# Attention and feed-forward kernel on eight cores: another order of work in the first column quarter

**Profiler page.** How to read it: one execution, slowest core, us unless ns; L and a number is a source line. 1 busy time by engine, 2 the same in 40 slices (tenths; PEclk the granted TensorE clock), 3 DMA queues, 4 the chain that set the end, 5 groups by cost and what they waited for, 6 DMA issues and landing times.

```text
span 394.3 us, 5314 instructions; the slowest of 8 cores (370.4 to 394.3 us)
## 1 busy us (share of the span) xinstructions
PE 359.1 (91%) x2120; PEld 226.2 (57%) x2120; DVE 295.6 (75%) x462; ACT 191.3 (49%) x260; POOL 118.2 (30%) x63
## 2 busy tenths in 40 slices
PE   8999999999989899999999996098199999999997
PEld 3547454545434445566467443067178887878786
DVE  0767969778696976766574996993487999899971
ACT  2366575878636383763552227305715782352300
POOL 0120202127341514128100004840222944186400
PEclk9988888888888888889999999669689999999999
DMA  7999300000000202022992110089145400100011
GB/s 162 333 310 330 145 2 0 0 2 1 0 2 0 106 2 106 1 108 53 228 213 42 27 27 1 0 122 317 43 176 203 157 0 2 55 27 28 2 53 55
DMA packets 7928, 33.89 MB, mean 86 GB/s; under 512 B 992, under 2 KB 1760, under 8 KB 4832
## 3 DMA queue, kind: packets, MB, share of 16 engines
q1 hardware_dynamic: 7184, 29.10, 23.4%
q0 software_dynamic: 576, 4.19, 5.2%
q10 hardware_dynamic: 144, 0.26, 0.4%
HBM read 29.36 MB, written 4.19 MB: 85 GB/s over the span
## 4 chain that ended last, share of the span: by engine, by line
PE 56%; DVE 22%; issue 10%; DMA 7%; SPq 2%; ACT 2%; POOL 0%; DVEq 0%; ACTq 0%
PE bank L1105 17%; PE bank L1107 16%; PE bank L1106 16%; DMA w_split<-in_wT 4%; PE bank L1311 3%; DMA xb<-in_x 3%; DVE a_split L732 3%; DVE spare L732 2%; DVE prob L732 2%; DVE arena L904 2%; DVE xb L939 2%; PE bank L1198 2%; DVE xb L919 2%; DVE spare L888 1%; PE bank L1121 1%
## 5 line engine op out<-in xcount | busy, mean ns | idle before, releaser
L676 POOL TENSOR_TENSOR w_raw<-w_raw 128x1024 f32<-128x1024 f32 x16 | 43.3, 2716 | 98.5 <-DVE prob L732 73.7
L1105 PE MATMUL bank<-arena 128*128 128x512 f16 x128 | 55.8, 436 | 2.0 <-DVE arena L974 1.3
L1106 PE MATMUL bank<-arena 128*128 128x512 f16 x128 | 55.8, 436 | 0.0
L1107 PE MATMUL bank<-arena 128*128 128x512 f16 x128 | 55.7, 435 | 0.0
L441 ACT ACTIVATE prob<-bank,warm,scalars 128x512 f32<-128x512 f32 x32 | 24.9, 778 | 29.1 <-DVE warm L811 29.1
L638 POOL TENSOR_TENSOR arena<-spare,arena 128x512 f16<-128x512 f32 x14 | 15.9, 1155 | 53.1 <-ACT arena L437 53.1
L809 DVE TENSOR_REDUCE warm<-bank 128x1 f32<-128x512 f32 x32 | 22.0, 687 | 9.3 <-PE bank L1107 9.1
L939 DVE SCALAR_TENSOR_TENSOR xb<-bank,scalars,xb 128x256 f32<-128x256 f32 x42 | 20.1, 479 | 11.3 <-PE bank L1107 10.9
L648 POOL TENSOR_TENSOR w_split<-w_raw,w_split 128x2048 f16<-128x2048 f32 x4 | 16.3, 4079 | 40.3 <-ACT w_split L488 40.3
L676 POOL TENSOR_TENSOR w_split<-w_split 128x1024 f32<-128x1024 f32 x8 | 20.7, 2600 | 23.4 <-DVE spare L732 21.0
L1105 PEld LDWEIGHTS bank<-arena 128*128 128x128 f16 x128 | 13.9, 109 | 22.2 <-issue 20.4
(11 more groups left out here) (220 smaller groups left out, 996.3 us busy)
## 6 DMA issues: line engine op xcount, KB each, us to landing
w_raw<-in_wT SPq DMA_DIRECT2D x12, 1024.0 KB, 7.8
xb<-in_bias POOLq DMA_DIRECT2D x4, 1024.0 KB, 17.1
w_split<-in_wT SPq DMA_DIRECT2D x4, 1024.0 KB, 13.5
out_x<-xb SPq DMA_DIRECT2D x14, 256.0 KB, 2.6
xb<-in_x SPq DMA_DIRECT2D x2, 1024.0 KB, 14.7
xb<-in_x SPq DMA_DIRECT2D x3, 512.0 KB, 10.2
yT_store<-in_ctx SPq DMA_DIRECT2D x2, 512.0 KB, 10.0
yT_store<-in_lora_aT SPq DMA_DIRECT2D x1, 1024.0 KB, 18.6
```

The source lines that it names most:

```text
L676: pool.tensor_tensor(block_raw(q, HOME[j], h), block_raw(q, minuend, h), block_raw(q, subtrahend, h), ALU.subtract).then_inc(t_made, 1)
L1105: pe.matmul(dst, lhs[0], rhs[0], start=first, stop=False, skip_group_check=read_between)
L1106: pe.matmul(dst, lhs[0], rhs[1], start=False, stop=False, skip_group_check=read_between)
L1107: return pe.matmul(dst, lhs[1], rhs[0], start=False, stop=last, skip_group_check=read_between)
```

**Timings so far.**

| what | value |
|---|---|
| time, median of 3 runs | 396.04 us (395.83 to 396.5) |
| time of the profiled execution | 396.05 us |
| its span on the slowest core (core 5) | 394.3 us |
| spans of the eight cores | 394.0, 392.2, 375.3, 370.4, 391.1, 394.3, 393.4, 390.3 us |
| their mean granted TensorE clock | 0.894, 0.897, 0.964, 0.971, 0.897, 0.894, 0.893, 0.897 |
| busy, TensorE / VectorE / ScalarE / GpSimd | 359.1 / 295.6 / 191.3 / 118.2 us |
| HBM read and written | 29.36 and 4.19 MB |

**Task.**

```python
x = x + xattn(layernorm(x), ctx_1024, Wq, Wk, Wv, Wskip)     # per batch: 256 rows x 2048
y = layernorm(x)
out = x + y @ W.T + bias + sum_n 2 * lora_weights[n] * (y @ lora_A[n].T) @ lora_B[n]   # W is 2048 x 2048
```

**Modification.** On SyncE the first two loads of quarter 2's weights are listed after the stores of row tiles 0 and 1, and all four ahead of the stores of row tiles 2 and 3; before, they came after the store of row tile 2. On ScalarE all weight sums of quarter 1 come ahead of the row halves of batch 1, and block B11 is made between the row sums of batch 1. On VectorE the row sums of batch 0 are made one by one among the low halves of batch 1, the scale of quarter 1 is made before `row_sums(1, 0)`, and `add_lora`/`add_result` of row tile 2 come ahead of block B21. On TensorE the two small products for that scale move from row tile 2 to row tile 1, into bank 0. No computation is added or left out.

```diff
@@ sync
-            for rt in range(RT - 1):
+            for rt in range(CT):
                 sp.wait_ge(result, rt + 1)
                 store(0, rt, cols(0))
             sp.wait_ge(q0_read, 1)
...
             sp.wait_ge(ffn_done, RT)
             load_w(2, 1)
             load_w(2, 3)
-            sp.wait_ge(result, RT)
-            store(0, RT - 1, cols(0))
+            for rt in range(CT, RT):
+                sp.wait_ge(result, rt + 1)
+                store(0, rt, cols(0))
@@ scalar
-            for c in range(WC - 1):
-                next_weight_sum(1, c, c)
-            for g in range(GROUPS):
+            next_weight_sum(1, 0, 0)
+            next_weight_sum(1, 1, 1)
+            next_weight_sum(1, 2, 2)
+            sums_hi(0, 0)
+            next_weight_sum(1, 3, 3)
+            for g in range(GROUPS - 1):
                 rows_hi(1, g)
-                if g == 1:
-                    sums_hi(0, 0)
-            next_weight_sum(1, WC - 1, WC - 1)
+            sums_hi(0, 1)
+            rows_hi(1, GROUPS - 1)
             lora_hi(1)
-            sums_hi(0, 1)
             sums_hi(1, 0)
+            block_high(1, B11)
             sums_hi(1, 1)
             for q in range(1, Q):
                 for j in range(BLOCKS):
-                    block_high(q, j)
+                    if q > 1 or j != B11:
+                        block_high(q, j)
@@ vector (row_sums is split into row_sum(b, h, i), i from 0 to 3)
             rows_whole(0, 0, 0)
+            lora_lo(0)
             rows_whole(0, 0, 1)
             row_sums(0, 0)
-            lora_lo(0)
-            for g in range(3):
-                rows_lo(1, g)
             sums_lo(0, 0, 0)
+            sums_lo(0, 0, 1)
+            rows_lo(1, 0)
+            rows_max(1)
+            rows_lo(1, 1)
+            rows_whole(0, 1, 0)
+            rows_lo(1, 2)
+            rows_whole(0, 1, 1)
             rows_lo(1, 3)
-            sums_lo(0, 0, 1)
+            row_sum(0, 1, 0)
             rows_lo(1, 4)
-            rows_whole(0, 1, 0)
+            row_sum(0, 1, 1)
             rows_lo(1, 5)
-            rows_whole(0, 1, 1)
+            row_sum(0, 1, 2)
             rows_lo(1, 6)
+            row_sum(0, 1, 3)
+            whole_max(1, bank[0])
             rows_lo(1, 7)
-            rows_max(1)
-            row_sums(0, 1)
+            sums_lo(0, 1, 0)
+            sums_lo(0, 1, 1)
+            rows_whole(1, 0, 0)
+            rows_whole(1, 0, 1)
+            dve.wait_ge(w_all, 1)
+            weight_scale(1, bank[0][:, 0:1])
+            row_sums(1, 0)
             lora_lo(1)
             add_lora(0, 0)
             add_result(0)
-            sums_lo(0, 1, 0)
-            sums_lo(0, 1, 1)
-            whole_max(1, bank[4])
-            rows_whole(1, 0, 0)
-            rows_whole(1, 0, 1)
-            row_sums(1, 0)
-            dve.wait_ge(w_all, 1)
-            weight_scale(1, bank[4][:, 0:1])
-            add_lora(0, 1)
-            add_result(1)
             sums_lo(1, 0, 0)
             sums_lo(1, 0, 1)
             rows_whole(1, 1, 0)
             rows_whole(1, 1, 1)
             row_sums(1, 1)
+            add_lora(0, 1)
+            add_result(1)
             block_low(1, B11, 0)
             block_low(1, B11, 1)
             sums_lo(1, 1, 0)
             sums_lo(1, 1, 1)
+            add_lora(0, 2)
+            add_result(2)
             block_low(1, B21, 0)
             block_low(1, B21, 1)
-            add_lora(0, 2)
-            add_result(2)
@@ tensor
-            ffn(1, lambda k: k % 2 or transpose_between(k // 2 + BEFORE))
+            def second_tile(k):
+                if k % 2 == 0:
+                    transpose_between(k // 2 + BEFORE)
+                if k == 5:
+                    pe.wait_ge(h_lo, 1)
+                    weight_turned(1, bank[0])
+                if k == 13:
+                    weight_whole(1, bank[0])
+            ffn(1, second_tile)
             lora_down(1)
-            def first_reduction(k):
-                if k == 1:
-                    pe.wait_ge(y_lo, 2 * GROUPS)
-                    weight_turned(1, bank[4])
-                if k == 6:
-                    weight_whole(1, bank[4])
-            ffn(2, first_reduction)
+            pe.wait_ge(w_ready, 2)
+            ffn(2)
             ffn(3)
```

More of the change, by code:

```diff
@@ L888, in rows_whole, with row_sum @@
                 dve.tensor_tensor(y32[:, i, :, :], y_half(b, 0, h, i), y_half(b, 1, h, i), ALU.add).then_inc(y32_done, 1)
-            def row_sums(b, h):
[L892 to L900, removed]
+            def row_sum(b, h, i):
+                n = 8 * b + 4 * h
+                if i:
+                    dve.wait_ge(s_made, n + i)
+                else:
+                    dve.wait_ge(y32_done, 4 * b + 2 * h + 2)
+                if i == 0:
+                    made = dve.tensor_tensor(s_square(1, 1), s_square(0, 1), s_square(1, 1), ALU.add)
+                elif i == 1:
+                    made = dve.tensor_tensor(s_square(0, 1), s_square(0, 0), s_square(0, 1), ALU.subtract)
+                elif i == 2:
+                    made = dve.tensor_tensor(s_square(0, 0), s_square(1, 1), s_square(0, 0), ALU.subtract)
+                else:
+                    made = dve.tensor_tensor(s_square(1, 0), s_square(1, 0), s_square(0, 0), ALU.subtract)
+                made.then_inc(s_made, 1)
+            def row_sums(b, h):
+                for i in range(4):
+                    row_sum(b, h, i)
             def sums_lo(b, h, i):
```

**After the run.** The kernel now needs 6.0% less time.

| | before | after |
|---|---|---|
| time, median of 4 | 395.95 us (395.83 to 396.5) | 372.33 us (372.15 to 372.55) |
| ratio | | 0.9402, 95% interval 0.9362 to 0.9443 |
| profiled execution, and its span | 396.05, 394.3 us | 372.39, 370.6 us |
| TensorE busy, share of the span | 359.1 us, 91% | 354.5 us, 96% |
| median span of the cores without the stretch at clock 0.81 (see below) | 373.5 us | 349.0 us |

The change saves 23.6 us; 369 us, range 365 to 377, was predicted.

What follows compares the result with a forecast made beforehand. After quarter 0 TensorE was held not by its own work but by waits of 2.5, 11.1 and 9.5 us; 30 us could go, less 3 for VectorE being late, so 27 off 396.0 gives 369 us, range 365 to 377.

Steps and rivals of the forecast that it cites:

- VectorE's idle time would take the work, and B11 would be ready near 233 us: Quarter 0: VectorE, idle about 16 us between 186 and 240 us, fills much of that; GpSimd's differences begin some 9 us earlier.
- Row tile 2's addition near 241 us: Before quarter 1's first lora product: the addition comes ahead of B21, about when its reader arrives; the wait was 11.1 us.
- The loads near 234 and 240 us, landing by 252: Quarter 2's weight loads: issued near 234 and 240 us instead of 257.6, landed by about 252, ahead of T2.
- The 9.5 us stood in front of T2: Quarter 1: TensorE waits 9.5 us before T2, as late loads delay ScalarE's sums and T2 until 280.3 us.
- not 263: Quarter 1: TensorE should reach T2 near 263 us, with the loads landed by about 252.
- 30 us to gain, less 3 for VectorE being late: After quarter 0: 23.1 us of waits, the remainder halved clock and lesser stalls; 3 us kept for lateness with B21 and T1.
- the 268.5 us computed for unbroken work: End of quarter 1's T2 product: ten products of 2.63 us and four lora products of 0.65 from 239.5 us, instead of 298.57.
- The way to the other side: ScalarE's sums hold transposes and quarter 0; clock 0.82 over the last 155 us costs some 30 us: 399 us, slower chance 0.03.

**Why the prediction was right, and what it had wrong.**

**The main cause.** After quarter 0 TensorE stood still three times: 2.5 us for block B11's low half, 11.1 us for the addition of row tile 2, and 9.5 us for a chain that began with late weight loads. The change cuts these 23.1 us to 3.4 (0.7 in front of block B21, 2.7 in front of B22), and with them most of the time at lowered clock that follows a long wait: the mean granted clock from 240 to 300 us rises from 0.80 to 0.97. Both parts are shown by runs, compared on cores that had no long stretch at clock 0.81. With only the loads of quarter 2's weights moved ahead of two stores, the kernel saves 11.6 us, and the 9.5 us vanish while the other two waits stay (2.5 and 9.4 us). With only the order on VectorE, ScalarE and TensorE changed, it saves 17.6 us: the first two waits vanish, and the third stays (8.2 us; over the eight cores 7.2 to 9.6, against 7.5 to 10.7 in before). Together they save 24.5, not 29.2, since with both in place VectorE, slowed by GpSimd, becomes the next limit: it holds TensorE 2.7 us in front of B22, and the clock falls behind that wait. With GpSimd's differences in quarter 1 shortened as well, the kernel is 29.8 us faster than before.

**VectorE's idle time would take the work, and B11 would be ready near 233 us.** Right: VectorE is busy for 47.1 us between 186 and 240 us instead of 37.2, B11's low half ends at 233.0 us, and GpSimd's differences run from 231.9 to 245.1 us instead of 241.5 to 254.7, mostly under quarter 0.

**Row tile 2's addition near 241 us.** Right: it ends at 241.0 us, and the first lora product does not wait. But its place in the list is not what carries the gain: with the addition put back behind B21's low halves the kernel loses only 2.0 us. The rest of the 17.6 us fits with all of VectorE's work lying some 9.6 us earlier; that is read from the trace and not from a run of its own. Neither the interleaved pieces of quarter 0, nor the earlier scale of quarter 1, nor ScalarE's order was tried one by one.

**The loads near 234 and 240 us, landing by 252.** Right: they are issued between 233.9 and 240.5 us, and the last one's sum begins at 251.2.

**The 9.5 us stood in front of T2.** This step was wrong. In the kernel before, the first product behind that wait, at 284.1 us, reads `spare`, which is B22's ring buffer (`prob` is T2's, L919 `add_lora`, L939 `add_product`):

```profile
281.45 1.28 DVE L732 SCALAR_TENSOR_TENSOR prob<-w_raw,scalars,prob 128x1024 f16<-128x1024 f32 x1 [11.82 <-ACT prob L507]
282.65 0.75 DVE L919 SCALAR_TENSOR_TENSOR xb<-bank,scalars,xb 128x512 f32<-128x512 f32 x1
283.43 0.48 DVE L939 SCALAR_TENSOR_TENSOR xb<-bank,scalars,xb 128x256 f32<-128x256 f32 x1
...
284.06 0.37 PE L1105 MATMUL bank<-spare,arena 128*128 128x256 f16 x1 [9.53 <-DVE xb L939]
```

B22 comes before T2; it adds into the same accumulation as T1 and waits until VectorE has added T1's product. VectorE lists T2's first low half ahead of that addition, and T2's high half waited for the weight sums. So late loads blocked a product that does not use them, by the order of one engine's list. The deadline was therefore about 258 us in the changed kernel, when T1's products end, and not 263. The loads met it, with sums done at 253.2, about 5 us ahead. That the wrong place of the wait did not spoil the total is luck, not part of the reasoning.

**30 us to gain, less 3 for VectorE being late.** The 3 us were the term that was mis-sized: the addition of T2's product starts at 274.67 us, 23.9 us earlier than before but 6.2 us behind the 268.5 us computed for unbroken work. Of these, 3.4 us are waits in front of B21 and B22, and about 1.7 us the clock that fell behind the second. The windows of the changed kernel (TensorE busy, clock, DMA share, GB/s):

```profile
255.00:258.00 3.00, 3.00 (x27) 1.00 0.03 5
258.00:261.00 3.00, 0.48 (x5) 1.00 0.00 0
261.00:264.00 3.00, 2.83 (x14) 0.54 0.00 0
264.00:267.00 3.00, 3.00 (x24) 0.89 0.00 0
267.00:270.00 3.00, 3.00 (x30) 1.00 0.75 246
```

Three us at 0.54 and three at 0.89 lose 3 x 0.46 + 3 x 0.11 = 1.7 us (core 0 of the same execution has the same waits and no such fall). What makes VectorE late is GpSimd: while it runs, a pair of VectorE instructions takes 6.67 us instead of 2.4. With T1's and T3's differences of quarter 1 cut to a quarter of their elements the kernel is 5.3 us faster, about those 3.4 + 1.7 us. The prediction had this stretch in its rows (6.66 us a pair before) and knew that only the start moved, yet allowed too little for it. Of the remaining 1 us, 0.3 are two small products for quarter 2's scale, which the sum left out; the rest is not traced.

The stretched instructions read both inputs from SBUF; `add_lora` and `add_result`, with one input from PSUM, take 0.74 and 0.75 us within GpSimd's run and outside it. The Trainium skill, page "SBUF — State Buffer", section "Who interferes with whom", says that a VectorE instruction with two SBUF inputs contends with a GpSimd instruction that reads SBUF, and one with at most one SBUF input, outside the modes that take two ports, does not. The trace agrees: 3.3 us against 1.2 for one low half, and no difference for the additions.

**The way to the other side** was that unbroken work would lower the clock over the last 155 us, and that ScalarE's new order would hold quarter 0. (155 us of work at 0.82 of the clock would take 34 us longer, a little more than the 30 us it gave.) Neither is seen in the changed kernel: TensorE is busy for all of the 54 us from 186 to 240, and the profiled core shows a clock of 1.00 from 186 to 258 us and again from 267 us on. A deeper fall does exist, though. Beside the experiments, two cores of the kernel before once stood at a mean clock of 0.84 and took 411 us, two cores of the kernel with the addition put back once at 0.82, with 400 us, and four of the kernel with the shorter differences once at 0.82 to 0.83, with 394 to 399 us. As the kernel before shows it too, these runs don't tie it to unbroken work, and the four executions of the changed kernel are too few to say how often it comes.

**What to carry to other kernels.**

Where engines and the load queue work through fixed lists, ask of each long wait what stands ahead of the releasing instruction, not only what that instruction needs: here a store held up four loads, and the low half of a later block held up the addition that an earlier block waited for. Price two such causes with one run each, and expect less than their sum when both are removed: here 24.5 us instead of 29.2, because the next limit, VectorE beside GpSimd, shows only then. When GpSimd must run beside VectorE, place it so that VectorE's instructions with a PSUM input fall into its run, and those with two SBUF inputs outside.

**What the hardware showed that was not expected.**

- GpSimd pays for the overlap too: its four differences take 13.22 us beside VectorE's low halves, against 2.35 us for one where less collides, 9.4 for four. The order of the two additions and B21's low halves alone changes B21's pair from 5.25 to 6.67 us.
- Taking away 3.4 us of waits gave about 5 us; on the profiled core the wait of 2.7 us in front of B22 was followed by 3 us at a mean clock of 0.54, near the lower of the two levels (1.2 of 2.4 GHz), and 3 us at 0.89.
